# Three moves of GpSimd and ScalarE work in a four-layer network on one core: the expert weights' split, the last chunk's scatter, the norm after the experts

## What was changed

1. The split of expert weights moves from the first attention to the ternary stage, in 34 half pieces with two load buffers; `slot_x` is cleared there by SP.
2. The slots of all chunks are kept. The attention stages scatter chunks 0 to 6, and the last chunk is staged and scattered by GpSimd at the start of `sparse_ffn`. There SP loads three experts' weights ahead of the rows.
3. In the loop that ends `sparse_ffn`, ScalarE computes the second weighted part and the scaling (`x * rstd + shift`); GpSimd computes `shift`; VectorE keeps the first part, one addition and the statistics.

```diff
@@ Gate
     def pool_stage(self, pool, norm, c):
-        pool.wait_ge(norm.xn_ready, c + 1)
+        if norm is not None:
+            pool.wait_ge(norm.xn_ready, c + 1)
         wait(pool, self.sent, 16 * 2 * NB * c)
...
     def pool_send(self, pool, c):
+        pool.wait_ge(self.slot_ready, c + 1)
+        pool.tensor_copy(self.xrow[:, :, D + 1], self.first[:, c, :]).then_inc(self.chosen, 1)
         pool.wait_ge(self.row_staged, c + 1)
         pool.wait_ge(self.staged, c + 1)
-        pool.wait_ge(self.slot_ready, c + 1)
+        pool.wait_ge(self.chosen, c + 1)
         for i in range(2 * NB):
...
@@ ExpertSplit
-    def pool_split(self, pool, n, layer, e, to):
...
+    def pool_piece(self, pool, n):
+        pool.wait_ge(self.loaded[n % 2], 16 * (n // 2 + 1))
         wait(pool, self.stored, 16 * n)
+        pool.tensor_copy(self.both[:, 0, :], self.raw[n % 2][:]).then_inc(self.hi_ready, 1)
         pool.wait_ge(self.hi_ready, n + 1)
+        pool.tensor_tensor(self.both[:, 1, :], self.raw[n % 2][:], self.both[:, 0, :].bitcast(F32),
                            ALU.subtract).then_inc(self.lo_ready, 1)
         pool.wait_ge(self.lo_ready, n + 1)
+        halves = self.net.split_w[n // 2][:, 0:EB].rearrange("p (k h w) -> p k h w", k=2, h=2)
+        pool.dma_start(halves[:, :, n % 2, :], self.both[:].bitcast(F32)).then_inc(self.stored, 16)
+        self.pool_load(pool, n + 2)
@@ softmax_attention, gpsimd
-                if experts is not None:
-                    experts.pool_begin(pool)
-                    experts.pool_split(pool, 0, EXPERTS[1][0], E, EXPERTS[0][1] + E)
-                    for c in range(NC):
-                        body(c)
-                    experts.pool_end(pool)
...
-                    with pool.Fori(1, NC) as c:
+                    for c in range(1, NC - 1):
                         norm.pool_root(pool, c)
                         gate.pool_send(pool, c - 1)
                         gate.pool_stage(pool, norm, c)
-                    gate.pool_send(pool, NC - 1)
+                    gate.pool_send(pool, NC - 2)
+                    norm.pool_root(pool, NC - 1)
@@ ternary_ffn
+        EARLY, EACH = 10, 4
...
             @block.gpsimd
             def _(pool):
-                each(pool, lambda c: norm.pool_root(pool, c))
+                experts.pool_begin(pool)
+                for n in range(EARLY):
+                    experts.pool_piece(pool, n)
+                norm.pool_root(pool, 0)
+                for c in range(1, NC):
+                    for n in range(EARLY + EACH * (c - 1), min(EARLY + EACH * c, experts.PIECES)):
+                        experts.pool_piece(pool, n)
+                    norm.pool_root(pool, c)
+                experts.pool_end(pool)
@@ linear_attention, gpsimd
-                with pool.Fori(0, NC - 1) as c:
+                for c in range(NC - 1):
                     gate.pool_stage(pool, norm, c)
                     norm.pool_root(pool, c + 1)
                     gate.pool_send(pool, c)
-                gate.pool_stage(pool, norm, NC - 1)
-                gate.pool_send(pool, NC - 1)
@@ sparse_ffn, sync
+                sp.wait_ge(table_ready, 1)
+                for t in range(WB - 1):
+                    load_expert(t)
+                sp.wait_ge(gate.sent, 16 * 2 * NB * NC)
+                for t in range(XB - 1):
+                    load_rows(t)
...
                 for c in range(NC):
                     wait(sp, yc_read, c - 1)
+                    wait(sp, second_ready, c - 1)
                     sp.dma_start(yc[c % 2][:], y3[c]).then_inc(yc_loaded[c % 2], 16)
@@ sparse_ffn, gpsimd
+                gate.pool_stage(pool, None, NC - 1)
+                gate.pool_send(pool, NC - 1)
...
                     pool.tensor_tensor(rstd[c % 2][:], ve[c % 2][:], net.m_half[:, 0:NB], ALU.pow).then_inc(rstd_ready, 1)
+                    pool.wait_ge(rstd_ready, c + 1)
+                    pool.tensor_tensor(shift[c % 2][:], minus[c % 2][:], rstd[c % 2][:], ALU.mult).then_inc(shift_ready, 1)
@@ sparse_ffn, scalar
+                def weigh_second(c):
+                    act.wait_ge(yc_loaded[c % 2], 16 * (c // 2 + 1))
+                    act.wait_ge(w_ready, 1)
+                    wait(act, yc_read, c - 1)
+                    for j in range(NB):
+                        ins = act.activation(second[c % 2][:, blk(j)], yc[c % 2][:, j, 1, :], ACT.Copy,
+                                             scale=w2[:, c * NB + j:c * NB + j + 1])
+                    ins.then_inc(second_ready, 1)
+                def scale(c):
+                    i = c % 2
+                    act.wait_ge(shift_ready, c + 1)
+                    wait(act, x_saved[i], 16 * (c // 2))
+                    if not last:
+                        wait(act, x_turned, c - 1)
+                    for j in range(NB):
+                        ins = act.activation(x_out[i][:, blk(j)], res[i][:, blk(j)], ACT.Identity,
+                                             bias=shift[i][:, j:j + 1], scale=rstd[i][:, j:j + 1])
+                    ins.then_inc(x_ready, 1)
+                weigh_second(0)
+                for c in range(NC):
+                    if c + 1 < NC:
+                        weigh_second(c + 1)
+                    scale(c)
+                    if not last and c:
+                        upper(c - 1)
@@ sparse_ffn, vector: combine(c)
-                    for j in range(NB):
-                        ins = dve.scalar_tensor_tensor(out=res[i][:, blk(j)], in0=yc[i][:, j, 1, :],
-                                                       scalar=w2[:, c * NB + j:c * NB + j + 1],
-                                                       in1=part[:, blk(j)], op0=ALU.mult, op1=ALU.add)
-                    ins.then_inc(yc_read, 1)
+                    dve.wait_ge(second_ready, c + 1)
+                    wait(dve, x_ready, c - 1)
+                    dve.tensor_tensor(res[i][:], part[:], second[i][:], ALU.add).then_inc(yc_read, 1)
...
+                    dve.tensor_scalar(minus[i][:], mv[i][:, :, 0], -1.0, None, ALU.mult)
                     dve.tensor_scalar(ve[i][:], mv[i][:, :, 1], EPS, None, ALU.add).then_inc(ve_ready, 1)
-                def scale(c):
...
-                        ins = dve.tensor_scalar(x_out[i][:, blk(j)], res[i][:, blk(j)], mv[i][:, j, 0:1],
-                                                rstd[i][:, j:j + 1], ALU.subtract, ALU.mult)
```

More of the change, by code:

```diff
@@ L156, in __init__ @@
         self.pos, self.picked = sb("pos", [P, NB, E]), sb("picked", [P, 2, NB, E])
-        self.slot_f, self.slot = sb("slot_f", [P, 2, NB]), sb("slot", [P, 2 * NB], U32)
+        self.slot_f, self.slot = sb("slot_f", [P, 2, NB]), sb("slot", [P, NC, 2 * NB], U32)
+        self.first = sb("first", [P, NC, NB])
         self.base, self.d2 = sb("base", [P, E]), sb("d2", [P, NC * NB])
@@ L251, in dve_place @@
         dve.tensor_reduce(self.slot_f[:], self.picked[:], AX.X, ALU.add).then_inc(self.stepped, 1)
-        wait(dve, self.sent, 16 * 2 * NB * c)
         dve.wait_ge(self.stepped, self.STEPS * c + 7)
         settle(dve, self.net)
-        dve.tensor_copy(self.xrow[:, :, D + 1], self.idxf[:, :, 0])
-        dve.tensor_copy(self.slot[:], self.slot_f[:].rearrange("p k j -> p (k j)")).then_inc(self.slot_ready, 1)
+        dve.tensor_copy(self.first[:, bass.ds(c, 1), :], self.idxf[:, :, 0].unsqueeze(1))
+        dve.tensor_copy(self.slot[:, bass.ds(c, 1), :], self.slot_f[:].rearrange("p k j -> p (k j)").unsqueeze(1)
+                        ).then_inc(self.slot_ready, 1)
     def pool_stage(self, pool, norm, c):
-        pool.wait_ge(norm.xn_ready, c + 1)
+        if norm is not None:
+            pool.wait_ge(norm.xn_ready, c + 1)
         wait(pool, self.sent, 16 * 2 * NB * c)
         wait(pool, self.staged, c)
-        settle(pool, self.net)
         pool.tensor_tensor(self.xrow[:, :, D], self.xrow[:, :, D], self.more_tokens[:], ALU.add).then_inc(self.staged, 1)
@@ L400 @@
 class ExpertSplit:
-    ZERO = 416
+    ZERO = 208
+    PIECES = 2 * sum(n for _, n in EXPERTS)
     def __init__(self, nc, ctx, net):
         self.net = net
[L406 to L411, removed]
+        sb = lambda n, s, dt=F32: ctx.enter_context(nc.sbuf_tensor(f"es_{n}", s, dt))
+        self.raw = [sb(f"raw{i}", [P, EW // 2]) for i in range(2)]
+        self.both = sb("both", [P, 2, EW // 2], F32R)
+        self.zero = sb("zero", [P, self.ZERO])
+        self.zero_made, self.zero_out, self.biases_out = ctx.sem("es_zero_made"), ctx.sem("es_zero_out"), ctx.sem("es_biases_out")
+        self.loaded = [ctx.sem(f"es_loaded{i}") for i in range(2)]
+        self.hi_ready, self.lo_ready, self.stored = ctx.sem("es_hi_ready"), ctx.sem("es_lo_ready"), ctx.sem("es_stored")
@@ new lines, in sp_clear, with source @@
+    def sp_clear(self, sp, c):
+        region = self.net.slot_x[bass.ds(c * SLOTS, SLOTS)].rearrange("(p n) d -> p (n d)", p=P)
+        times = SLOTS // P * XROW // self.ZERO
```

(76 more changed lines are left out.)

17 lines of the change are left out of this document (6 added, 11 removed).

## The computation

```python
# x: (8, 512, 128) = 4096 tokens of 128; after every part: x = layernorm(x + part(x))
# layer 0: softmax attention, sliding window      layer 1: recurrence, then the ternary feed-forward:
h = silu(tlin(x, w1)) * tlin(x, w2)               # 128 -> 512, ternary weights with a scale
h = gelu(tlin(h, h1)); h = gelu(tlin(h, h2))      # 512 -> 512, twice
y = tlin(h, w3)                                   # 512 -> 128
# layer 2 (and layer 3, which adds one shared expert over all tokens, and uses gelu):
logits = x @ W_router + b_router
top2_w, top2_i = top_k(logits, 2); g = softmax(top2_w)
y = sum_k g[k] * (relu(x @ W1[e_k] + b1) @ W2[e_k] + b2)   # e_k = top2_i[k], 8 experts, 128 -> 512 -> 128
```

## Where the time went without the edit

| | us |
|---|---|
| median of 3 runs (2431.04 to 2447.71) | 2433.78 |
| the profiled execution's own time | 2443.34 |
| its span in the trace | 2441.5 |
| TensorE busy | 1935.7 (79%) |
| VectorE busy | 1623.3 (66%) |
| ScalarE busy | 1215.7 (50%) |
| GpSimd busy | 639.4 (26%) |

### One profiled run, no edit

The page is one execution under the profiler, slowest core; times in us unless marked ns, Lnnn a source line. Parts: engine busy times, 40 slices in busy tenths (PEclk is TensorE's granted clock), DMA queues, the critical chain, the costliest instruction groups (busy, mean ns, idle before and its releaser), DMA issues. The chain is left out here.

```text
span 2441.5 us, 38445 instructions
## 1 busy us (share of the span) xinstructions
PE 1935.7 (79%) x11700; PEld 1424.5 (58%) x11700; DVE 1623.3 (66%) x4344; ACT 1215.7 (50%) x2077; POOL 639.4 (26%) x626
## 2 busy tenths in 40 slices
PE   3999999838754999979999999929944877549990
PEld 2676676625433777746666666618833766437770
DVE  4777777649876555547777777627756766536766
ACT  2565655426533445436666666508832222138870
POOL 3111222229721000010011111125650023321662
PEclk9999999969966999979999999959975999869995
DMA  6233343323100000000011111026731000022753
GB/s 201 67 113 108 112 146 125 124 99 147 80 32 29 1 9 9 9 22 19 22 32 30 30 30 30 23 77 213 242 110 59 5 26 26 31 100 94 219 189 105
DMA packets 74268, 191.94 MB, mean 79 GB/s; under 512 B 14780, under 2 KB 33119, under 8 KB 64816
## 3 DMA queue, kind: packets, MB, share of 16 engines
q1 hardware_dynamic: 55104, 125.34, 16.3%
q0 software_dynamic: 19056, 65.29, 7.7%
HBM read 105.04 MB, written 57.72 MB: 67 GB/s over the span
## 5 line engine op out<-in xcount | busy, mean ns | idle before, releaser
L1043 ACT ACTIVATE L_attn_probs<-L_attn_SE 128x384 f32<-128x384 f32 (+1 forms) x640 | 334.7, 533 | 349.3 <-PE L_attn_SE L847 176.6
L1149 DVE TENSOR_REDUCE L_attn_mx<-L_attn_SM 128x1 f32<-128x256 f32 (+3 forms) x1024 | 398.4, 434 | 128.4 <-PE L_attn_SM L814 64.8
L346 POOL TENSOR_TENSOR rstd<-ve,m_half 128x4 f32<-128x4 f32 x48 | 51.8, 1079 | 1127.3 <-DVE ve L340 1127.2
L823 PE MATMUL L_attn_SE<-L_attn_qm_st,L_attn_k_head 128*128 128x256 f32 (+2 forms) x1024 | 322.8, 382 | 4.1 <-DVE L_attn_qm_st L1169 1.9
L814 PE MATMUL L_attn_SM<-L_attn_k_head,L_attn_q_st 128*128 128x256 f32 (+2 forms) x1024 | 313.2, 380 | 9.8 <-DVE L_attn_mx L1149 9.0
L2671 POOL DMA_INDIRECT token_y<-L_ffn_ytok,L_ffn_home x184 | 197.8, 1075 | 216.8 <-DVE L_ffn_ytok L2850 172.3
L814 PEld LDWEIGHTS L_attn_SM<-L_attn_k_head,L_attn_q_st 128*128 128x128 f32 x1024 | 192.6, 196 | 56.5 <-DVE L_attn_mx L1149 29.6
L2909 DVE TENSOR_TENSOR L_ffn_h_lo<-L_ffn_h,L_ffn_h_hi 128x512 fp32r<-128x512 f32 x216 | 151.6, 702 | 103.8 <-ACT L_ffn_h_hi L2764 100.3
L823 PEld LDWEIGHTS L_attn_SE<-L_attn_qm_st,L_attn_k_head 128*128 128x128 f32 x1024 | 189.7, 195 | 36.2 <-ACT L_attn_probs L1043 20.8
L2763 ACT ACTIVATE L_ffn_h<-L_ffn_H,L_ffn_ew 128x512 f32<-128x512 f32 x216 | 149.5, 692 | 93.1 <-PE L_ffn_H L468 86.0
L889 PE MATMUL L_attn_OT<-L_attn_probs,L_attn_vals 128*32 128x256 f32 (+3 forms) x2048 | 152.2, 404 | 1.3 <-ACT L_attn_probs L1043 1.2
(11 more groups left out here) (427 smaller groups left out, 4697.0 us busy)
## 6 DMA issues: line engine op xcount, KB each, us to landing
L_ffn_ew<-split_w SPq DMA_DIRECT2D x47, 1026.5 KB, 6.5
split_w<-es_both POOLq DMA_DIRECT2D x17, 1026.5 KB, 5.7
slot_x<-es_zero POOLq DMA_DIRECT2D x8, 2080.0 KB, 9.1
L_attn_k_head<-L_attn_k_st SPq DMA_DIRECT2D x256, 64.0 KB, 2.0
L_ffn_wt<-L_ffn_weight_rows SPq DMA_DIRECT2D x8, 2048.0 KB, 7.0
x_tok<-x_new SPq DMA_DIRECT2D x48, 256.0 KB, 2.3
L_ffn_xs<-slot_x SPq DMA_DIRECT2D x46, 260.0 KB, 2.8
es_raw<-in_L_ffn_w POOLq DMA_DIRECT2D x17, 514.5 KB, 6.4
```

The source lines that it names most:

```text
L823: mm = pe.matmul(SE[s % NSE][:, col:col + nb * P], k_head[g][:, r, a * P:(a + 1) * P], qm_st[g % 2][:, b0 * P:(b0 + nb) * P], start=not wi ...
L1043: act.activation(probs[(g * N + s) % NP][:, lo:hi], SE[s % NSE][:, lo:hi], ACT.Exp).then_inc(exp_done, 1)
L1149: last = dve.tensor_reduce(mx[:, GH * g + r, a:a + 1], SM[s % 2][:, used:used + nu * P], AX.X, ALU.max)
```

## Forecast, written ahead of the run

No one engine was taken to bound the whole kernel; the change acts mostly at stage ends, where one engine's chain sets the time. Terms -19 - 13 + 2 - 9 + 3 = -36 us gave 2398 us, range 2380 to 2418.

## Measured

Faster: a run takes 0.75% less time than it did.

| | us |
|---|---|
| before, median of 10 runs (2429.05 to 2447.71) | 2435.63 |
| after, median of 10 runs (2411.89 to 2428.05) | 2419.36 |
| ratio, with 95% interval | 0.9925 [0.9906, 0.9945] |
| predicted | 2398, range 2380 to 2418 |
| profiled executions' own times, before and after | 2443.34, 2420.25 |

The account below looks back on a forecast made before the run.

Parts of the forecast that it names:

- early weight loads: Start of layer 3's expert stage: they give back some of the delay from chunk 6's scatter, leaving 2 us lost.
- First attention: First attention stage: 5 us off for a last root held behind a weight split, some 4 for a freer start.
- a freer start: Start of the first attention: some 4 us off.
- Tiles of both expert stages: Expert tiles of layers 2 and 3: no term in the sum, predicted difference 0 in each.
- Norm loops: Loop ending both expert stages: VectorE's chain shortened, 1.2 us for each of 8 chunks in both, 19 us off.
- the handshakes: Norm loops: row loads, second product and GpSimd's shift give back about 0.9 of 2.1 us saved per chunk.
- Ternary stage: Ternary stage: four pieces between roots fit at 7 us each; ten ahead of the first may delay it; 3 us lost.
- Borders: Linear attention's end: second scatter moves under dense jobs, 13 us off; third layer: scatter ahead of last root, 2 lost.
- The strongest way to the other side: Ternary stage: 10 us pieces make GpSimd pace it, adding about 80 us, near 2475; slower by over 1%: 0.04.

## Looking back

### Why the prediction was right in direction and wrong in size

**The main cause of the measured outcome.** The change saves 16 us, 2435.6 to 2419.4. It takes the splitting of the expert weights off GpSimd's first attention, where it stretched VectorE's passes, held the last norm root and loaded the DMA engines: that stage is 33 us shorter, and with the splitting and the clearing of the slots put back there the kernel takes 30 us more. Against that stands a side effect of the change's own early weight loads, which turned the order of the steady loads round: putting the order back alone gives 2399.35 us, 20 us less. By the stages of the two profiled executions the move is worth -25.7 us, the borders -12.5, the norm loops -10.8, the tiles +22.9 and the rest +3.0, together -23, where the medians differ by -16; the execution of before lies 8 us above its median. The runs with one part put back give 30.3, 20.0 and 13.7 us for 25.7, 22.9 and 10.8, so a part is known to about 5 us. The forecast of 2398 us had neither the move at its size nor the load order at all. That it missed its range by only 1.4 us is luck: two errors of 20 and 23 us have opposite signs.

**First attention: forecast -9, measured -33. This step failed.** The prediction took 5 us for a norm root that a split held up, and 4 us for a freer start; it treated GpSimd's arithmetic as costing nobody else anything. The root was read rightly: VectorE waited 6.0 us for it, 1.1 after. The start was worth more, 7.4 us in the first 50 us of the stage; it goes with the transfers, since the kernel before with only the arithmetic left out loses 7.5 us there too. Two things were missing. The step from the last instruction to the next stage fell from 5.7 to 1.6 us. And between start and end the stage fell back by 16.8 us, in steps where VectorE's passes were stretched. The trace of before had the evidence: the passes that make `q_st` and `k_st`, the same instruction on the same shape, took 751 and 752 ns at the median but up to 2,803 ns, with means of 1,057 and 897 ns over the stage. All 13 that took over 800 ns started while GpSimd was subtracting or casting, and ended 0.5 to 0.6 us after it. After, the largest is 755 ns. `qm_st`, which has one operand in PSUM, was 688 ns in both. TensorE waits for the maxima that VectorE computes, and those waits fell from 20.8 to 7.6 us. The Trainium skill's page "SBUF — State Buffer", section "SBUF: two separate sides", says that VectorE and GpSimd share a port pair as an exclusive lock, which a VectorE instruction with two SBUF inputs contends for only against a GpSimd one that reads SBUF, the second to start being blocked. This case's trace agrees: 2,803 ns against 752 where both inputs are in SBUF and the pass started 0.1 us after the subtraction, 688 ns unchanged where one is in PSUM. In the kernel before with only the arithmetic left out, the loads and stores kept, no pass was stretched, the stage was 21 us shorter (13 of them in the passes, 8 at the end) and the whole kernel 19.7. The other 12 of the 33 us stay with the transfers; which of them, the split's or the clearing's, stays open. TensorE's clock is not the main cause: granted 0.96 over the stage before and 0.98 after (1.00 is 2.4 GHz), with 414 and 409 us of matmuls, so at most 5 us can have come that way.

**Tiles of both expert stages: forecast 0, measured +23. This step was missing.** The prediction spoke of "early weight loads" only as a help at the start. It did not follow the loop behind them: with three weight loads ahead of the rows, every later tile's 260 KB of rows goes out 1.2 us behind a 1,026 KB weight load on the same queue. Landing rose from 2.8 to 4.7 us at the median, and TensorE waited for rows in 12 more tiles of layer 2 and 10 of layer 3. The order alone put back, the early loads kept: landing 2.8 us, no such wait, the tiles of both layers 22.8 us shorter, the kernel 20 us faster. The page "DMA: Bandwidth & Descriptors" of the Trainium skill, section "Queues, rings and completion order", says that on each DMA engine the descriptors of an issuing engine's queue are consumed in ring order; the 4.7 us behind the large load against 2.8 us ahead of it agree. The waits themselves show 9.4 us beyond the start in layer 2 and 8.0 in layer 3, less than the 12.6 and 10.3 us lost; where the rest of it shows stays open.

**Norm loops: forecast -19 (1.2 us for each of 16 chunks), measured -11 by the stages and -13.7 by the run with the old loop. This term was too large.** The mechanism was right: VectorE's chain sets the pace, and it became shorter. Its size was misread from the rows. The prediction took the second weighting as 4 x 348 ns and the scaling as 4 x 343 ns, 2.8 us a chunk, but neighbouring launches overlap: four take 1.14 and 1.11 us, and the same rows have them as busy 9.1 and 8.9 us for 32. With 0.7 us for the addition that replaces them, 1.6 us a chunk were to be had and not 2.1; the traces show 1.4, a chunk of 4.8 us before and 3.4 at best after. From this the prediction took 0.9 for the handshakes. In the last loop the distance of two residual additions went from 4.63 to 3.87 us on average, 0.76 us saved in each of seven distances; the loop's start and end lost 0.9. With the rows read rightly and the same 0.9 handed back the forecast would have been 0.66 x 16 = 10.6 us; that this meets the 10.8 is in part luck, as the 0.9 was a guess. Part of what was handed back is seen: SP issues the next chunk's load behind the save of the scaled output, the scaling takes 1.65 us a chunk on ScalarE, and VectorE waited three times for these rows in the last loop, 2.2 us in all.

**Ternary stage: forecast +3, measured +7.5. The size was too small.** With the splitting moved back this stage takes 280.7 us again (280.6 before, 288.1 changed), so the move costs the 7.5. The splitting comes in 34 pieces. The ten ahead of the first norm root held it by 7.9 us, as the prediction allowed, and the stage loses about 4 us there. It loses 1.1 us at its start, and 2.1 us between its last instruction and the next stage, which the prediction did not count; this division is read from the trace alone. The low parts of the activations, with two SBUF inputs, went from 693 to 799 ns at the mean, 96 of them, the same meeting of VectorE and GpSimd as in the first attention; but after the first root the stage falls no further behind although the stretching goes on (up to 1.65 us a pass), so here it cost next to nothing.

**Borders: forecast -13 and +2, measured -12.6 and +1.2. Right.** The scatter of the last chunk does move under the shared expert's products at the end of the linear attention, and stays in the way in layer 2, where the rows are needed at once.

**The strongest way to the other side**, pieces of 10 us pacing GpSimd and 2475 us, did not come about, but it was not far off: from the tenth piece to the last they came 7.9 us apart on average (6.1 to 10.3), norm roots included, so four took 31.6 us of the 32.6 that a chunk takes. No root after the first was held for more than 1.6 us. The kernel came out on the slow side of the range for another reason, the load order.

### What to carry to other kernels

When work leaves or enters a slow engine that "has time", look at the minimum, median and maximum of the neighbours' instructions, not only at the queue behind it: one shape with a median of 752 ns and a maximum of 2,803 ns is a cost that goes away with the move. Whether it costs anything at the new place depends on whether that engine sets the pace there: 16.8 us in the attention, next to nothing in the ternary stage. When a preload is put ahead of a loop, write out the order of the steady loads that follows from it: here the small load that is needed next fell in behind a load four times its size, and that gave back more than the whole change earned. And when a time is added up from a group's row, use its busy time: count times mean counts overlapping launches twice.

### What the runs showed of the hardware

- A 128x512 VectorE pass with two SBUF inputs took about 750 ns alone and up to 2,803 ns beside GpSimd's 128x1024 subtraction (2.4 us) and cast (1.0 us) in SBUF. The same engine's pass with one PSUM operand stayed at 688 ns.
- A 260 KB load issued about 1.2 us behind a 1,026 KB load on the same queue landed after 4.7 us at the median; ahead of it, after 2.8 us.
- Scaling and shifting four 128x128 blocks, SBUF to SBUF, took 1.65 us on ScalarE (1.1 us on VectorE); weighting four of them took about 1.3 us on ScalarE. One launch of the four on VectorE is listed with 343 to 348 ns, but four in a row took 1.1 us.
- Two executions of the same first attention code lay 10 us apart (451.7 and 442.0 us), in waits of its first microseconds; the cause stays open.
